# A merged first stage for adjacency, router and shared experts, with the context rotation in the experts' stage

## The chip, the cores and the metric

One core of a Trainium2 chip runs the whole program. The time is device microseconds from one launch; three runs of the kernel before are given by their median. 0.3% is about 6 us here.

## The reference

The program computes two layers on x (4 x 512 x 512, f32) with a context ctx (4 x 512 x 128). Each of four blocks adds to x what it makes of the layer-normalised x:

```
x = x + blend(ctx, norm(x))      # similarity of ctx rows, top 153 of 512 kept, sigmoid, symmetrised, blended
x = x + moe(norm(x))             # 8 experts of 352, the best 2 of a row; shared expert of 704: silu(x sw1) * (x sw3) @ sw2
x = x + attention(norm(x), ctx)  # 16 heads, keys and values from the rotated context
x = x + ffn(norm(x))             # 2048 wide
```

In the blend, a row's threshold is its 153rd largest similarity; `A = sigmoid(sim) * (sim >= threshold)`, and `(1 - g) * norm(x) + g * (A + A.T) / 2` is added. The router is `softmax(x gate_w)`, its two largest. The attention's weights are folded ahead of time, head by head, into `wqc`, `wvo` and `wkr` (they don't depend on x).

## The kernel before

Rows of x stay in SBUF as 16 tiles of 128 rows (`keep.x`), four tiles to a batch. Matmuls that have to be exact are made of f16 halves: a matrix is split into high and low half, and `split_matmuls` (L149) issues three f16 matmuls for one product (lines L153, L154, L155). Each stage is a block in which every engine has its own program, in order, with semaphores between the engines, and a barrier at its end. The stages in order:

- `stage_adjacency` (L204), a loop over four batches. VectorE searches the threshold (`search`: four probes that count on 128x512 tiles, L510; a recount, L542; masked maxima, L552 and L554; `bisect` only if that fails), masks (L606), scales x (L618), adds A and its transpose (L622, L627), takes statistics and normalises rows (L120). TensorE makes the similarities of the next batch (L650, L655), folds four heads' weights a batch (L673, L677, L680), transposes A (L699) and the normalised rows (L144). ScalarE copies out of PSUM. GpSimd makes the low halves of the head weights (L393 to L395) and rotates two context pieces a batch (L401 to L406), eight in all. SP loads two heads ahead into double buffers and stores the folded weights, the rotated context (`kvs`) and zeros into scratch memory. The router's scores (matmuls of 8 columns) follow at the end.
- `stage_router` (L720), 16 tiles at once: two best experts of each row, softmax, and each row's place in the list sorted by expert. ScalarE normalises the rows again (L780), SP loads the first shared weights.
- `stage_ffn` as "f0" (L1120 on): the shared experts in two groups of 384 columns (352 used), each over four batches; for each block of 128 columns 12 gate and 12 up matmuls, then down. GpSimd meanwhile scatters every row twice to scratch (`scatter`, L1819, 32 indirect DMAs).
- `stage_experts` (L885): 39 tiles of 128 rows in sorted order. GpSimd splits the experts' weights (L973, L974, L976), three pieces for each of eight experts, and loads the next ones.
- `stage_combine` (L1357), `stage_attention` (L1415) and `stage_ffn` as "f1".

What orders the work is the text of each engine's program: there is no scheduler. The barrier between stages waits for all engines.

## Time and profile before

| | us |
|---|---|
| median of three runs | 1987.84 (1987.56 to 1992.77) |
| the profiled execution's own time | 1992.16 |
| its span, first to last instruction | 1990.5 |
| TensorE matmuls busy | 1727.4 (87%) |
| VectorE busy | 1135.2 (57%) |
| ScalarE busy | 692.0 (35%) |
| GpSimd busy | 476.8 (24%) |

The profile is of one execution. Busy shares are averages over stages with different limits, so they are to be read by stage; a matmul's busy time overlaps that of the next, so a stage in which TensorE works without a gap shows close to its whole length. A wait is put down to whichever event came last before the instruction.

### The profile page before, as it was taken

The page shows a single profiled execution, that of the slowest core. Times are in us where ns is not written, and L with a number is a line of the kernel's source. Part 1 is how long each engine was busy: PE and PEld are TensorE (multiplying, and loading weights), DVE is VectorE, ACT ScalarE, POOL GpSimd, SP SyncE. Part 2 cuts the span into 40 slices and gives each one's busy share as a digit, 9 for nine tenths or more (in the row PEclk, how much of TensorE's full clock was granted, in tenths as well). Part 3 has the DMA queues.
Part 4 walks back from the last instruction along what each step waited for, and adds up shares of the span by engine and source line. Part 5 has one row for each costly group of instructions (what it writes and reads, how often), then busy time and mean ns, then how long its engine had stood idle before and what let it go on. Part 6 is the DMA issues. An engine that isn't in the chain of part 4 may idle for free. (4 is left out here: it accounts for less than half of the span.)

```text
span 1990.5 us, 29469 instructions
## 1 busy us (share of the span) xinstructions
PE 1727.4 (87%) x10324; PEld 863.7 (43%) x10325; DVE 1135.2 (57%) x2382; ACT 692.0 (35%) x1422; POOL 476.8 (24%) x530
## 2 busy tenths in 40 slices
PE   6355429998899993599999999999969999999999
PEld 3233314443566661244444444444435444444444
DVE  6889873433222223587888888777756334333332
ACT  3233341101223331466666666666623111111100
POOL 2234336000777301332432332222200000000000
PEclk7666659999999996899999999999989999999999
DMA  7346236000545324300000000000030000100001
GB/s 244 116 161 203 86 144 243 1 1 32 175 165 173 116 79 140 135 12 1 28 17 1 22 22 1 1 1 1 2 127 22 22 22 22 43 1 1 1 27 59
DMA packets 68245, 132.81 MB, mean 67 GB/s; under 512 B 14880, under 2 KB 25376, under 8 KB 66592
## 3 DMA queue, kind: packets, MB, share of 16 engines
q1 hardware_dynamic: 54960, 86.93, 12.8%
q0 software_dynamic: 9456, 36.97, 5.5%
q10 hardware_dynamic: 3712, 7.34, 1.0%
q8 instruction: 74, 1.21, 0.2%
q14 instruction: 43, 0.35, 0.1%
HBM read 89.01 MB, written 42.21 MB: 66 GB/s over the span
## 5 line engine op out<-in xcount | busy, mean ns | idle before, releaser
L1502 POOL TENSOR_SCALAR p<-p,rinv 128x512 f32<-128x512 f32 x256 | 185.1, 736 | 434.0 <-DVE rinv L1715 434.0
L1205 ACT ACTIVATE f_silu<-f_psG 128x512 f32<-128x512 f32 x88 | 52.5, 597 | 553.5 <-PE f_psU L155 553.5
L1254 DVE SCALAR_TENSOR_TENSOR f_silu<-f_psU,f_silu 128x512 f32<-128x512 f32 x88 | 60.8, 691 | 311.0 <-ACT f_silu L1205 311.0
L1645 ACT ACTIVATE p<-psS,nmx 128x512 f32<-128x512 f32 x256 | 173.7, 683 | 137.2 <-DVE nmx L1719 137.1
L1724 DVE TENSOR_TENSOR pT<-psT,pT 128x512 f16<-128x512 f32 x256 | 174.6, 683 | 49.5 <-ACT pT L1638 49.4
L1638 ACT ACTIVATE pT<-psT 128x512 f16<-128x512 f32 x256 | 138.9, 594 | 82.3 <-PE psT L1545 79.8
L1719 DVE TENSOR_REDUCE nmx<-psS 128x1 f32<-128x512 f32 x256 | 163.7, 680 | 3.7 <-PE psS L1531 1.8
L153 PE MATMUL f_psD<-f_w,f_hT 128*128 128x512 f16 x352 | 133.4, 379 | 0.0
L154 PE MATMUL f_psD<-f_w,f_hT 128*128 128x512 f16 x352 | 133.4, 379 | 0.0
L155 PE MATMUL f_psD<-f_w,f_hT 128*128 128x512 f16 x352 | 133.4, 379 | 0.0
L1239 DVE SCALAR_TENSOR_TENSOR x<-f_psD,x 128x512 f32<-128x512 f32 x96 | 65.1, 688 | 97.3 <-PE f_psD L155 97.3
L1518 PE MATMUL psQK<-xT_later,wqc 128*128 128x512 f16 x384 | 96.5, 389 | 15.5 <-DVE K L1700 15.5
L1531 PE MATMUL psS<-K,Q 64*128 64x512 f16 x768 | 106.6, 383 | 1.0 <-ACT p L1645 1.0
L1545 PE MATMUL psT<-ident,p 64*128 64x64 f32 x2048 | 91.9, 230 | 16.4 <-DVE pT L1724 16.3
L153 PE MATMUL f_psG<-xT_later,f_w 128*128 128x512 f16 x256 | 98.0, 383 | 8.6 <-DVE xT_later L133 8.6
L1545 PEld LDWEIGHTS psT<-ident,p 64*128 64x128 f32 x2048 | 75.1, 139 | 68.2 <-issue 59.8
L1568 PE MATMUL psO<-wvo,cx 128*128 128x512 f16 x256 | 97.1, 379 | 1.9 <-DVE cx L1706 1.9
L153 PE MATMUL psC<-pT,kvs 128*128 128x512 f16 x256 | 98.6, 385 | 0.0
L154 PE MATMUL f_psG<-xT_later,f_w 128*128 128x512 f16 x256 | 98.0, 383 | 0.0
L155 PE MATMUL f_psG<-xT_later,f_w 128*128 128x512 f16 x256 | 98.0, 383 | 0.0
L154 PE MATMUL psC<-pT,kvs 128*128 128x512 f16 x256 | 97.6, 381 | 0.0
L155 PE MATMUL psC<-pT,kvs 128*128 128x512 f16 x256 | 97.5, 381 | 0.0
(295 smaller groups left out, 3639.7 us busy)
## 6 DMA issues: line engine op xcount, KB each, us to landing
e_raw<-in_w_e POOLq DMA_DIRECT2D x19, 768.0 KB, 4.7
f_raw<-in_w SPq DMA_DIRECT2D x12, 1024.0 KB, 4.8
expert_inputs<-zeros SPq DMA_DIRECT2D x8, 1280.0 KB, 8.3
e_x<-expert_inputs SPq DMA_DIRECT2D x39, 256.0 KB, 2.7
expert_outputs<-e_y SPq DMA_DIRECT2D x39, 256.0 KB, 2.0
f_raw<-in_w_s SPq DMA_DIRECT2D x6, 768.0 KB, 6.3
x<-in_x SPq DMA_DIRECT2D x4, 1024.0 KB, 9.3
r_wq<-in_wq SPq DMA_DIRECT2D x16, 256.0 KB, 2.7
```

The costliest lines, as they stand in the source:

```text
L153: nc.tensor.matmul(out, lhs(0), rhs(0), start=i == 0, stop=False)
L154: nc.tensor.matmul(out, lhs(0), rhs(1), start=False, stop=False)
L155: last = nc.tensor.matmul(out, lhs(1), rhs(0), start=False, stop=i == n - 1)
L1502: nc.gpsimd.tensor_scalar(p32[n % 2][h][:, :], p32[n % 2][h][:, :], rinv[:, n % 2, h:h + 1], 1.0, ALU.mult, ALU.mult).then_inc(s_norm, 1)
L1518: last = nc.tensor.matmul(psQK[:, :], *all_mm[i], start=i == 0, stop=i == len(all_mm) - 1)
L1531: last = nc.tensor.matmul(psS[h][:, :], Q[p % 2][rows, i, t * P:(t + 1) * P], K[p % 2][rows, j, :], start=(i, j) == (0, 0), stop=(i, j) == ...
L1545: last = nc.tensor.transpose(psT[part][:, (h * NT + l) * R:(h * NT + l + 1) * R], p32[n % 2][h][rows, l * P:(l + 1) * P], keep.ident[rows, ...
L1568: nc.tensor.matmul(psO[t % 2][:, :], cs(0), ws(0), start=k == 0, stop=False)
L1638: nc.scalar.activation(half_of(n, part, 0), turned_half(part), ACT.Copy).then_inc(s_thi, 1)
L1645: nc.scalar.activation(p32[i][h][:, :], psS[h][:, :], ACT.Exp, bias=nmx[:, i, h:h + 1], accum_out=rsum[:, i, h:h + 1]).then_inc(s_exp, 1)
L1719: nc.vector.tensor_reduce(nmx[:, n % 2, h:h + 1], psS[h][:, :], AX.X, ALU.max, negate=True).then_inc(s_max, 1)
L1724: nc.vector.tensor_tensor(half_of(n, part, 1), turned_half(part), half_of(n, part, 0), ALU.subtract).then_inc(s_tlo, 1)
```

## The change

`stage_adjacency`, `stage_router` and the "f0" run of `stage_ffn` become one block, `stage_first`. In step b of its loop, which is written out, each engine does batch b of the adjacency, the four heads that go with it, and the shared experts of batch f = b - 1; the last batch's shared experts run behind the loop, beside the router.

- The shared experts' 704 hidden columns are five blocks of 128 and the last 64 gate columns and 64 up columns in one mixed block (`MIX`, computed second). All their weights stay in SBUF (`SharedWeights`), split in six pieces during the first batch. One PSUM bank holds the gate block (`psG`), two the up blocks.
- Products, the mixed block's low half and the additions to x are VectorE's; the high halves ScalarE's; five low halves a batch GpSimd's (VectorE's in the last batch).
- The low halves of the head weights go from GpSimd to VectorE (`folded_low`). x is scaled (`scaled`) and rows are normalised (`normed`) on ScalarE.
- Head weights have one buffer each in place of two, refilled in three parts, each after its last reader: `load_folded`, `load_query`, `load_kr`. Zeros are stored one piece a head from the seventh head on; the experts' first weights are loaded at heads 12 and 13.
- The context rotation stands in `stage_experts` on GpSimd behind its last weight split; its buffers are the two raw weight buffers cut in thirds.

```diff
@@ -201,164 +201,263 @@
...
+class SharedWeights:
...
+    HID, FULL = 2 * HV, 5
+    REST = HID - FULL * P
...
+        self.up = [sc.sb(f"s_w{m}", [P, 2, KD, self.HID], FP16) for m in range(2)]
+        self.mixed = sc.sb("s_mixed", [P, 2, KD, 2 * self.REST], FP16)
+        self.down = sc.sb("s_w2", [P, 2, self.FULL + 1, D], FP16)
...
+    MIX = 1
...
+        xT = [sc.sb(f"xT0_{i}", [P, KD, 2, S], FP16) for i in range(2)]
+        rows = sc.sb("A_then_rows", [P, T, D])
...
+        stage = [rows[:, t:t + 3, :].rearrange("p t n -> p (t n)") for t in (8, 12)]
...
+        psA, psG = sc.ps("f_psA"), sc.ps("f_psG")
+        psU = [sc.ps(f"f_psU{i}") for i in range(2)]
+        psD = [sc.ps(f"f_psD{i}") for i in range(2)]
+        psT = [sc.ps(f"f_psT{i}") for i in range(2)]
...
+            def load_folded(h):
+                upto(sp, s_vps, h)
+                sp.dma_start(r_kcq[:, :, :], d["kcqT"][h, :, :].rearrange("(t p) k -> p t k", p=P)).then_inc(s_ra, 16)
+                sp.dma_start(r_qr[:, :, :], d["wqr"][h, :, :].rearrange("(t p) r -> p t r", p=P)).then_inc(s_ra, 16)
+                sp.dma_start(r_kckv[:, :], d["kckv"][h, :, :]).then_inc(s_ra, 16)
+                sp.dma_start(r_wo[:, :], d["woT"][ds(h * P, P), :]).then_inc(s_ra, 16)
+
+            def load_query(h):
+                upto(sp, s_pps, h)
+                sp.dma_start(r_wq[:, :], d["wq1"][ds(h * P, P), :]).then_inc(s_rq, 16)
+
+            def load_kr(h):
+                upto(sp, s_plo, h)
+                sp.dma_start(r_kr[:, :], d["wkr"][h, :, :]).then_inc(s_rk, 16)
+
...
+            for h in range(H):
+                b, hh = h // NT, h % NT
+                if hh == 0 and b >= 1 and b + 1 < B:
+                    load_ctx(b + 1)
+                if h + 1 < H:
+                    load_folded(h + 1)
+                if h % 2 == 0 and h >= 2:
+                    store_pair(h // 2 - 1)
+                if h + 1 < H:
+                    load_query(h + 1)
+                if hh == 1 and 1 <= b and b + 1 < B:
+                    load_x(b + 1, s_x)
+                if h >= 6 and h < 6 + E:
+                    store_zeros(h - 6)
+                if h in (12, 13):
+                    expert_load(sp, e_raw, s_eraw, d["w13_e"], d["w2_e"], h - 12)
+                if h + 1 < H:
+                    load_kr(h + 1)
...
+            def hidden(f, p):
+                j = full(p)
+                pool.wait_ge(s_hhi, 6 * f + p + 1)
+                nc.gpsimd.tensor_tensor(hT[:, j, 1, :], sg[p % 3][:, :], hT[:, j, 0, :], ALU.subtract).then_inc(s_hlo, 1)
...
-                        nc.gpsimd.tensor_tensor(st_q[pp][:, :, 1, e, :], c_q[:, :, :], st_q[pp][:, :, 0, e, :], ALU.subtract)
-                        nc.gpsimd.tensor_tensor(st_v[pp][:, e, 1, :], c_vo[:, :], st_v[pp][:, e, 0, :], ALU.subtract)
-                        nc.gpsimd.tensor_tensor(st_k[pp][:, 1, e, :], c_kr[:, :], st_k[pp][:, 0, e, :],
-                                                ALU.subtract).then_inc(s_plo, 1)
...
-                        nc.gpsimd.tensor_tensor(craw[:, :], craw[:, :], cos[:, :], ALU.mult)
-                        nc.gpsimd.tensor_tensor(crot[:, :], crot[:, :], sin[:, :], ALU.mult)
-                        pool.drain()
-                        nc.gpsimd.tensor_tensor(rope[:, :], craw[:, :], crot[:, :], ALU.add).then_inc(s_rope, 1)
...
+                load_piece(i)
+            pool.wait_ge(s_slo, 4)
+            for m in range(2):
+                last = nc.gpsimd.tensor_copy(sw.mixed[:, :, :, m * sw.REST:(m + 1) * sw.REST],
+                                             sw.up[m][:, :, :, sw.FULL * P:sw.HID])
+            last.then_inc(s_mix, 1)
+            for f in range(B - 1):
+                for p in range(6):
+                    if p != MIX:
+                        hidden(f, p)
+
...
+            pool.wait_ge(s_zst, 16 * E)
+            pool.wait_ge(s_place, 1)
+            for t in range(T):
+                for c in range(2):
+                    nc.gpsimd.indirect_dma_start(scratch.xs[:, :], bass.IndirectOffsetOnAxis(keep.place[:, c, t:t + 1], 0),
...
+            def silu(f, p):
+                if f < 0:
+                    return
+                a.wait_ge(s_g, 6 * f + p + 1)
+                low_of(a, f, p - 3)
+                q = slice(0, sw.REST) if p == MIX else slice(0, P)
+                nc.scalar.activation(sg[p % 3][q, :], psG[q, :], ACT.Silu, scale=1.0 / SC).then_inc(s_silu, 1)
+
...
+            def normed(b):
+                a.wait_ge(s_rstd, b + 1)
+                for n in range(NT):
+                    nc.scalar.activation(rows[:, 4 * b + n, :], keep.x[:, 4 * b + n, :], ACT.Identity,
+                                         bias=shift2[:, n:n + 1], scale=rstd2[:, n:n + 1]).then_inc(s_xn, 1)
+
...
+                f, h, more = b - 1, 4 * b, b + 1 < B
+                scores(f)
+                scaled(b)
+                silu(f, 0)
+                wc_out(h)
+                if b == 0:
+                    piece(0)
+                prepared(h)
                 if more:
...
+            def hidden(f, p):
+
+                if f < 0:
+                    return
+                v.wait_ge(s_silu, 6 * f + p + 1)
+                if p == MIX:
+                    r = sw.REST
+                    nc.vector.scalar_tensor_tensor(sg[p % 3][0:r, :], psG[r:P, :], 1.0 / SC, sg[p % 3][0:r, :],
+                                                   ALU.mult, ALU.mult).then_inc(s_h32, 1)
+                else:
+                    n = 5 * f + full(p)
+                    v.wait_ge(s_u, n + 1)
+                    nc.vector.scalar_tensor_tensor(sg[p % 3][:, :], psU[n % 2][:, :], 1.0 / SC, sg[p % 3][:, :],
+                                                   ALU.mult, ALU.mult).then_inc(s_h32, 1)
...
+            def folded_low(h):
+                e = h % 2
+                v.wait_ge(s_phi, h + 1)
+                nc.vector.scalar_tensor_tensor(st_q[:, :, 1, e, :], psA[:, WQ:WQ + KD * R].rearrange("p (k r) -> p k r", k=KD),
+                                               SC, st_q[:, :, 0, e, :], ALU.mult, ALU.subtract)
+                nc.vector.scalar_tensor_tensor(st_v[:, e, 1, :], psT[e][:, :], SC, st_v[:, e, 0, :], ALU.mult, ALU.subtract)
+                nc.vector.scalar_tensor_tensor(st_k[:, 1, e, :], r_kr[:, :], SC, st_k[:, 0, e, :], ALU.mult,
+                                               ALU.subtract).then_inc(s_plo, 1)
+
...
+                if b == 0:
+                    low_piece(0)
+                probed(b, 1)
+                if b == 0:
+                    low_piece(1)
+                hidden(f, 0)
+                folded_low(h)
+                probed(b, 2)
+                hidden(f, 1)
+                if b == 0:
+                    low_piece(2)
+                probed(b, 3)
+                hidden_low(f, MIX)
+                hidden(f, 2)
+                folded_low(h + 1)
+                if b == 0:
...
+                    low_piece(4)
+                eights(b, (2, 3))
+                folded_low(h + 2)
+                picked(b)
+                hidden(f, 4)
+                masked(b)
...
+            def down(f, t):
+                if f < 0:
+                    return
+                upto(pe, s_acc, 4 * f + t - 1)
+                if t == 0 and f + 2 < B:
+                    pe.wait_ge(s_sim, 4 * (f + 2) + 4)
+                if t == 1 and f + 1 < B:
+                    pe.wait_ge(s_badread, f + 2)
+                cols = slice(t * P, (t + 1) * P)
+                for p in range(6):
...
+                folded(h + 3)
+                gate(f, 5)
+                folded_query(h + 3)
+                up(f, 5)
+                turned(b, 0)
+                turned(b, 1)
+                down(f, 0)
+                turned(b, 2)
+                turned(b, 3)
+                down(f, 1)
+                down(f, 2)
+                normed(b, 0)
+                normed(b, 1)
+                down(f, 3)
+                normed(b, 2)
+                normed(b, 3)
+            f = B - 1
...
+            hidden(f, 0)
...
+            nc.vector.tensor_copy(keep.place[:, :, :], placef[:, :, :]).then_inc(s_place, 1)
+            hidden(f, 1)
+            hidden_low(f, 0)
+            for p in range(2, 6):
+                hidden(f, p)
...
+            third = [raw[i // 3][:, i % 3 * S:i % 3 * S + S] for i in range(6)]
+            cos, sin, same, turned = third[0], third[1], third[2:4], third[4:6]
...
+            for n in range(2 * B):
+                q, st = n % 2, st_c[n % 2]
+                pool.wait_ge(s_tab, 32 * (n // B + 1))
+                pool.wait_ge(s_rin[q], 32 * (n // 2 + 1))
+                nc.gpsimd.tensor_tensor(same[q], same[q], cos, ALU.mult)
+                nc.gpsimd.tensor_tensor(turned[q], turned[q], sin, ALU.mult)
+                pool.drain()
+                nc.gpsimd.tensor_tensor(same[q], same[q], turned[q], ALU.add).then_inc(s_rot, 1)
+                if n == B - 1:
+                    rope_tables(1)
+                pool.drain()
+                if n >= 2:
+                    pool.wait_ge(s_cst[q], 16 * (n // 2))
+                nc.gpsimd.tensor_copy(st[:, 0, :], same[q])
+                pool.drain()
+                nc.gpsimd.tensor_tensor(st[:, 1, :], same[q], st[:, 0, :], ALU.subtract).then_inc(s_rot, 1)
+                pool.wait_ge(s_rot, 2 * n + 2)
+                pool.dma_start(scratch.kvs[n, :, :], st[:, :, :].rearrange("p l n -> p (l n)")).then_inc(s_cst[q], 16)
+                if n + 2 < 2 * B:
+                    rope_in(n + 2)
...
-            with ExitStack() as c1:
-                s1 = Scope(nc, c1)
-                keep.normed(s1, "ffn0")
-                gate_w = s1.sb("gate_w_split", [P, KD, 2, E], FP16)
-                mv1, rstd1 = s1.sb("mv1", [P, B * NT, 2]), s1.sb("rstd1", [P, B * NT])
-                s8 = s1.sb("router_scores8", [P, B * NT, E])
-                stage_adjacency(nc, keep, d, scratch, gate_w, mv1, rstd1, s8)
-                xn = s1.sb("xn_rows", [P, B * NT, D])
-                s_rows = s1.sem("rows_scattered")
...
+            stage_first(nc, keep, d, scratch, e_raw, s_eraw)
+            stage_experts(nc, keep, d, scratch, e_raw, s_eraw)
```

Three places of the printed order. VectorE, second batch, from the recount's maxima to the picking; before, `rest` and `eight` are those of the search and nothing else stands between them:

```order
L552 SCALAR_TENSOR_TENSOR rest<-hit,sim 128x512
L554 MAX eight<-rest 128x8
L552 SCALAR_TENSOR_TENSOR rest<-hit,sim 128x512
L554 MAX eight<-rest 128x8
L552 SCALAR_TENSOR_TENSOR rest<-hit,sim 128x512
L554 MAX eight<-rest 128x8
L552 SCALAR_TENSOR_TENSOR rest<-hit,sim 128x512
L554 MAX eight<-rest 128x8
L556 TENSOR_SCALAR off<-cur 128x4
L558 TENSOR_TENSOR pick<-place,off 128x32
```

and now, with a product (`s_silu<-f_psU,s_silu`) and the low halves of a head's weights (`st_q`, `st_v`, `st_k`) in between:

```order
L804 SCALAR_TENSOR_TENSOR rest<-hit,sim 128x512
L806 MAX eight<-rest 128x8
L689 SCALAR_TENSOR_TENSOR s_silu<-f_psU,s_silu 128x512
L804 SCALAR_TENSOR_TENSOR rest<-hit,sim 128x512
L806 MAX eight<-rest 128x8
L804 SCALAR_TENSOR_TENSOR rest<-hit,sim 128x512
L806 MAX eight<-rest 128x8
L712 SCALAR_TENSOR_TENSOR st_q<-f_psA,st_q 128x4x64
L714 SCALAR_TENSOR_TENSOR st_v<-f_psT,st_v 128x512
L715 SCALAR_TENSOR_TENSOR st_k<-r_kr,st_k 128x64
L809 TENSOR_SCALAR off<-cur 128x4
L811 TENSOR_TENSOR pick<-place,off 128x32
```

Behind it, picking waits for what ScalarE and TensorE do for the head. TensorE at the end of a batch, before (`ps_T<-ident,A` transposes A, `ps_T<-ident,rest` the normalised rows):

```order
L655 MATMUL ps_sim<-KT,QT 128x512 x2
L654 ISA
L655 MATMUL ps_sim<-KT,QT 128x512
L654 REGISTER_ALU
L655 MATMUL ps_sim<-KT,QT 128x512
L699 MATMUL ps_T<-ident,A 128x128 x16
L704 REGISTER_ALU
L144 MATMUL ps_T<-ident,rest 128x128 x8
L144 MATMUL ps_sim<-ident,rest 128x128 x8
```

and now, in the second batch (`s_h` is the mixed block's hidden part, `f_psD` the down products of the batch before):

```order
L1078 MATMUL f_psT<-ident,A_then_rows 128x128 x8
L1148 MATMUL f_psD<-s_w,s_hT 128x512 x3
L1144 MATMUL f_psD<-s_w,s_h 128x512 x2
L1148 MATMUL f_psD<-s_w,s_hT 128x512 x12
L1078 MATMUL f_psT<-ident,A_then_rows 128x128 x8
L1148 MATMUL f_psD<-s_w,s_hT 128x512 x3
L1144 MATMUL f_psD<-s_w,s_h 128x512 x2
L1148 MATMUL f_psD<-s_w,s_hT 128x512 x15
L1144 MATMUL f_psD<-s_w,s_h 128x512 x2
L1148 MATMUL f_psD<-s_w,s_hT 128x512 x12
L1089 MATMUL f_psT<-ident,A_then_rows 128x128 x8
```

The down products of one batch stand between the transposes of the next. GpSimd right behind its last weight split in the experts' stage, where nothing stood before the stage's end:

```order
L1345 DMA e_raw<-in_rope_cos 128x512
L1346 DMA e_raw<-in_rope_sin 128x512
L1349 DMA e_raw<-in_ctx_both 128x512
L1350 DMA e_raw<-in_ctx_rot 128x512
L1349 DMA e_raw<-in_ctx_both 128x512
L1350 DMA e_raw<-in_ctx_rot 128x512
L1360 TENSOR_TENSOR e_raw<-e_raw 128x512
L1361 TENSOR_TENSOR e_raw<-e_raw 128x512
L1363 TENSOR_TENSOR e_raw<-e_raw 128x512
L1369 CAST st_c<-e_raw 128x512
L1371 TENSOR_TENSOR st_c<-e_raw,st_c 128x512
L1373 DMA kvs_scratch<-st_c 128x1024
```

The tables, the first pieces, then three operations, a cast and a subtraction for each of eight pieces have come behind the last split.

## Rows read from the trace of the kernel before

**Rows 1.** The page's 40 slices of the span: TensorE's busy tenths, its granted clock.

```profile
PE   6355429998899993599999999999969999999999
PEclk7666659999999996899999999999989999999999
```

**Rows 2.** Busy time by stage; columns: length, engines (instructions), clock, DMA share, GB/s.

```profile
0.00:278.20 278.20, 135.84 (x632) 90.36 (x633) 230.68 (x662) 87.76 (x188) 93.96 (x121) 0.66 0.49 161
278.20:294.96 16.76, 1.20 (x4) 0.93 (x4) 12.68 (x94) 12.98 (x19) 0.98 (x5) 0.50 0.37 141
294.96:490.20 195.24, 189.27 (x864) 85.08 (x864) 74.76 (x110) 23.96 (x31) 33.79 (x32) 0.97 0.17 64
490.20:761.00 270.80, 251.91 (x1560) 159.37 (x1560) 70.34 (x120) 80.06 (x159) 131.64 (x84) 0.97 0.42 140
```

**Rows 3.** The same for first, second and last batch of the adjacency stage.

```profile
20.40:83.40 63.00, 33.83 (x110) 21.98 (x110) 54.55 (x165) 20.13 (x45) 17.41 (x23) 0.62 0.51 167
83.40:149.30 65.90, 31.32 (x110) 20.78 (x110) 58.65 (x165) 21.12 (x46) 22.81 (x24) 0.66 0.44 145
...
215.00:276.20 61.20, 25.73 (x234) 21.11 (x234) 53.32 (x142) 17.99 (x39) 27.63 (x30) 0.58 0.42 143
```

**Rows 4.** Timeline, TensorE at the start of the shared experts: start, us, instruction.

```profile
300.36 0.63 PE L154 MATMUL f_psG<-xT_ffn,f_w 128*128 128x512 f16 x1
300.79 0.63 PE L155 MATMUL f_psG<-xT_ffn,f_w 128*128 128x512 f16 x1
```

**Rows 5.** Groups by line, adjacency: xcount, busy us, mean ns, idle before and releaser.

```profile
L394 POOL TENSOR_TENSOR st_v<-c_vo,st_v 128x512 f16<-128x512 f32 x16 | 20.4, 1274 | 0.0
...
L606 DVE SCALAR_TENSOR_TENSOR A<-sim,lo_t,A 128x512 f32<-128x512 f32 x16 | 18.2, 1195 | 5.6 <-issue 5.6
...
L618 DVE TENSOR_SCALAR x<-x,fa,fb (+1 forms) x16 | 9.3, 643 | 0.7 <-issue 0.6
...
L120 DVE TENSOR_SCALAR rest<-x,ln_meanvar,ln_rstd 128x512 f32 (+1 forms) x16 | 7.6, 542 | 0.0
```

**Rows 6.** Groups by line, shared experts, VectorE.

```profile
L1239 DVE SCALAR_TENSOR_TENSOR x<-f_psD,x 128x512 f32<-128x512 f32 x32 | 21.8, 688 | 22.5 <-PE f_psD L155 22.5
...
L1178 DVE SCALAR_TENSOR_TENSOR f_w<-f_raw,f_w 128x1536 f16<-128x1536 f32 x6 | 10.3, 1751 | 3.7 <-ACT f_w L1174 3.7
```

**Rows 7.** Timeline, first batch: VectorE's first two probes; TensorE's head products.

```profile
20.47 0.75 DVE L510 TENSOR_SCALAR_CACHE_REDUCE hit<-sim,cur 128x512 uint8 x1 [0.29 <-issue]
...
25.06 0.74 DVE L510 TENSOR_SCALAR_CACHE_REDUCE hit<-sim,cur 128x512 uint8 x1
...
17.23 1.08 PE L677 MATMUL ps_vo<-r_wo,r_kckv 128*128 128x512 f32 x2
...
28.24 1.28 PE L680 MATMUL ps_wq<-wc,r_wq 128*128 128x64 f32 x8
```

**Rows 8.** DMA issues: count, KB each, us from issue to landing.

```profile
expert_inputs<-zeros SPq DMA_DIRECT2D x8, 1280.0 KB, 8.3
...
r_kr<-in_wkr SPq DMA_DIRECT2D x16, 32.0 KB, 3.0
```

**Rows 9.** Timeline, VectorE in the router's stage, its last instruction.

```profile
292.55 0.18 DVE L862 CAST place_in_experts<-placef 128x32 uint32<-128x32 f32 x1
```

**Rows 10.** Timeline, GpSimd, first and last of 32 scatters.

```profile
295.73 1.11 POOL L1819 DMA_INDIRECT expert_inputs<-xn_rows,place_in_experts  x1 [16.22 <-POOLq L722]
...
337.62 1.36 POOL L1819 DMA_INDIRECT expert_inputs<-xn_rows,place_in_experts  x1 [0.30 <-issue]
```

**Rows 11.** Timeline, GpSimd: a rotation's first step; a weight load's issue; the last split.

```profile
263.89 1.27 POOL L401 TENSOR_TENSOR craw<-craw,cos 128x512 f32<-128x512 f32 x1 [4.71 <-DMA crot<-in_ctx_rot]
...
656.86 0.60 POOL L882 DMA_DIRECT2D e_raw<-in_w_e  x1 [0.29 <-POOL e_w L976]
...
667.51 3.10 POOL L976 TENSOR_TENSOR e_w<-e_raw,e_w 128x1536 f16<-128x1536 f32 x1 [0.16 <-issue]
```

**Rows 12.** Timeline, TensorE, first batch, the transposes after a wait.

```profile
77.22 1.94 PE L144 MATMUL ps_T<-ident,rest 128*128 128x128 f32 x8 [9.35 <-DVE rest L120]
```

1057 lines of the change are left out of this document (617 added, 440 removed).

## The prediction

> **What bounds the kernel now.** I read the page's slices first, then the busy time by stage, then groups by line, then the timeline. The slices show TensorE at 80% or more from the seventh slice to the fifteenth, but at 60% or less in the first six, where its clock digit is 5 to 7 [rows 1]; those six, 50 us each, are what is rewritten, with the three and a half behind them. By stage: adjacency with router scores 278.2 us, the router 16.8, the shared experts 195.2, the experts 270.8 [rows 2]. In the first, VectorE is the fullest (230.68 of 278.20 us), TensorE has 135.84 and a granted clock of 0.66; in the third TensorE has 189.27 of 195.24 at 0.97 and VectorE 74.76. So two stages with opposite limits stand one behind the other. A later batch takes 65.9 us, 58.65 of it VectorE's [rows 3]. What the change is worth is read from the time at which the experts' stage starts, 490.2 us now; nothing behind that is rewritten but GpSimd's rotation.
>
> **TensorE's work.** Shared experts before: 864 matmuls of 512 columns in 189.27 us [rows 2], 0.219 us each. After: 704 hidden columns packed as five full blocks and one mixed block of 64+64: 11 blocks of 12 matmuls and 4 x 17 down, 200 for a batch, 800 in all: 43.8 us a batch. The adjacency's own TensorE work is 31.32 us at clock 0.66 [rows 3], so 20.7 at full clock, with the router's small matmuls about 22. Together 66 us a batch at 2.4 GHz. At 1.2 GHz one f16 matmul follows the other by 0.43 us (300.36 to 300.79) [rows 4]: 85.4 + 41 + 3 = 129.
>
> **VectorE's work, a batch after the first.** From 58.65 [rows 3]: minus the scaling of x (9.3 us in four batches) and the LayerNorm rows (7.6), both now ScalarE's [rows 5]: -4.2. Plus the low halves of the head weights, which GpSimd loses: four times a 256-, a 512- and a 64-column instruction; a 512-column one that reads PSUM takes 0.688 [rows 6], so 1.3 each, 5.2. Plus six products, one low half (mixed block) and four takes of the previous batch: 11 x 0.69 = 7.6. The mask took 1.195 us on average while its kind takes 0.69 elsewhere [rows 5, 6]: that is GpSimd in the way. GpSimd had 22.81 us in such a batch [rows 3] and keeps five subtractions of at most 1.27 (its 512-column one, [rows 5]): I take back 2 us (bounds 0 and 5: all excess of the mask alone is 2.0 a batch, and the small operations show more). Sum 65.3.
> By the Trainium skill, SBUF — State Buffer, section "SBUF: two separate sides", VectorE and GpSimd share one port pair as an exclusive lock held for a whole instruction. If each of the five subtractions met a VectorE instruction with two SBUF inputs, 6.4 us would be lost again and the gain of 2 would be a loss of about 1; the mean of the mask agrees with the rule.
>
> **Hand-overs.** VectorE's queue is in order and now waits for TensorE and ScalarE inside the search, where it waited for nobody. I laid the printed orders of TensorE, ScalarE and VectorE of one batch side by side, counting from the batch's start, with a gate or up block at 2.6 us, a head's folded product 1.6 (0.6 to the wide one and 1.0 of it) and its query part 1.1, and a probe of the search 4.6 (20.47 to 25.06) to 5 [rows 7]:
> - TensorE is through scores, block 0 and head h's query part at 9.6; VectorE takes product 0 at 9.6 and that head's low halves at 11. No wait.
> - TensorE's gate block 2 can't start before VectorE has read the mixed block out of the only gate bank, after the third probe, at 17.9: TensorE idles some 4 us. Then gate, folded, up: 24.9; VectorE, ready at 23.4, waits 1.6 for its third product.
> - Head h+1's query part ends at 25.9, ScalarE has its high halves at 27.3, VectorE waits another 1.6.
> - Count, the eights, product 3 bring VectorE to 38; head h+2 is ready at 41.2: 3.2.
> - Picking and masking end at 48; head h+3, which TensorE may fold only once head h+2's low halves are taken, is ready at 50.3: 2.3. Its rotary part is loaded on SP's queue behind a store of zeros of 1280 KB that takes 8.3 us to land, where a load of that kind takes 3.0 [rows 8]: 1.5 more in two or three of the heads.
> - The end of a batch (transposes, normalised rows, halves, one PSUM pair for all) costs some 4, as it does today.
>
> Sum 14.2; so 79 us a batch. Bounds: 4 (nothing but the end of the batch) and 30 (each hand-over twice as late). I take 14 since it comes from the order itself. The last batch lacks the next one's statistics; today that saves 4.7 us (61.2 against 65.9, [rows 3]), so 74.
>
> **First batch.** It started at 20.4 and ended at 83.4 [rows 3]. Six low halves of shared weights come on VectorE: 1.75 for 1536 columns [rows 6], 1.6 for 1408, 10. Head weights +5.2, scaling and rows -4.2, contention -2: ends at 92. ScalarE's six high halves hide behind VectorE. The head weights' single buffers, refilled in three parts, cost nothing: heads are 9 us apart or more, a refill lands in about 3 [rows 8]; without that cover a late refill would cost up to 3 us a head. So the last batch is normalised at 92 + 79 + 79 + 74 = 324.
>
> **Tail.** Scores and their copy 2.5. The router's VectorE chain runs from the stage's start at 278.2 to 292.73 [rows 2, 9], 14.5; in it stand one product (0.7) and a wait of 2.3, since TensorE reaches the count matmuls only behind three shared blocks. Places are ready at 344. The scatter begins at 295.73 and its 32nd is issued by 338.98 [rows 10], 43.2 for 32; landing 2.5: **390**. TensorE beside it: it idles until VectorE takes the mixed block after the places (344.7), then eight blocks (21, slow clock at first +2.5) and 68 down matmuls (15), with waits 386. The scatter, hidden under the shared experts today, is the new end of the stage. The rows that are scattered are no longer normalised in the router's stage; ScalarE does it batch by batch.
>
> **Experts.** Same work, 270.8 us. The rotation leaves the first stage, where ScalarE waited for it. On GpSimd it now follows the last weight split, which ends at 670.6 [rows 11]. One piece: three operations of 1.27, a cast and a subtraction of at most as much, three DMA issues of 0.6 [rows 11], drains 0.6, together 8.8; eight of them 70, first loads 6, last store 2.5: 78.5 us, 749 on today's scale, while the experts' stage ends at 761 [rows 2]. Hidden by 12; a piece of 10.5 would end 2 us late. Those 78.5 us of GpSimd lie beside VectorE work that is mostly read from PSUM, with TensorE the bound: nothing. ScalarE has 21.12 us a batch today [rows 3]; six Silus, six casts, a table load and eight scalings of 0.7 make it some 35 of 79: nothing. Later stages: no change.
>
> **Sum.** Stage end 490.2 -> 390: -100. Against the profiled execution: span 1990.5 -> 1890, own time 1992.16 -> 1892. The median of the three runs, 1987.84, is 4.3 lower: **1888**.
>
> **Rivals.**
> - *Hand-overs twice as dear* (+16 in each of three batches). For: eight of them a batch, all queues in order, one gate bank. Against: TensorE has 13 us to spare in 79. Gives 1936.
> - *VectorE sets the pace*: no hand-over but the end of the batch, 69 us a batch, first batch 88. For: VectorE was 89% busy in a batch and little waited for. Against: TensorE's 66 has to fit exactly. -34 up to the last batch (64): 1854.
> - *Slower than before: TensorE keeps 1.2 GHz in the merged batches.* Batches of 131 at least: 92 + 393, tail 90 (176 f16 matmuls at 0.43 us, and the router): stage end 575, +85: 2073. It decides once more than about half of the merged batches is at 1.2 GHz (a batch of 112 gives 490). For: that very stage was granted 0.66 today, and transposes that follow 9.35 us of idle TensorE take 1.94 us for eight [rows 12]. Against: TensorE had half of the time idle there; slices 10 and 11 with busy digit 8 have clock digit 9 [rows 1], and my longest gap is 4 us in place of 9. The Trainium skill, TensorE: Matmul & The Clock Gate, section "HAM oscillation — how this bites in real kernels", says that a kernel whose matmul groups are parted by waits falls back to half rate each time; by that rule this rival's time would be the one.
> - *The rotation sticks out*: pieces of 12 us, 14 us late: 1902. For: its DMAs are written by the engine that computes.
> - *No change*: the scatter or the head loads hold the stage until 485 or so; I see no row for it.
>
> **Chances.** Forecast 0.60 (its own range 1864 to 1914: contention, hand-overs of 8 to 22 us); dear hand-overs 0.20; VectorE's pace 0.10; rotation 0.05; no change 0.02; slow clock 0.03. The range, down to most of VectorE's pace and well into the dear hand-overs: 1852 to 1932. A measurement of this kernel tells about 0.3% (6 us) from nothing. Faster 0.95, same 0.02, slower 0.03.
>
> **What would show it.** The first write of the experts' stage near 390; batches of VectorE 79 us apart with VectorE above 80% busy; granted clock above 0.85 from 92 to 324; 32 scatters between 344 and 388 with TensorE's last down matmul shortly before their end; GpSimd's last store to the context scratch before the experts' last one; attention and the last stage as long as today. Wrong if a batch takes 90 us or more, if the clock there is still near 0.66, or if the gather of the combine stage waits for GpSimd.

## The result, and the profile after

| | us |
|---|---|
| kernel after, median of four runs | 1912.43 (1909.58 to 1916.04) |
| kernel before, median of four runs | 1988.07 (1987.56 to 1992.77) |
| ratio after to before | 0.9615, 95% interval 0.9594 to 0.9637 |
| profiled execution after: own time, span | 1912.1, 1910.4 |

The change saves 76 us where 100 were forecast. From profiled execution to profiled execution it is 1992.16 to 1912.1, 80 us, so 20 us of work or waiting are to be found; the other 4 are the distance of the profiled execution of before from its median, which I had carried over and which the kernel after doesn't show.

The page's slices of the kernel after. From the third slice to the ninth TensorE is busy for 60 to 80%, where the first six slices of before had 20 to 60%; its clock digits there are 8, 9 and one 7 in place of 6 and 5 [rows 1]:

```profile
PE   5478768769999936999999999999979999999999
PEclk7599899879999967999999999999989999999999
```

Busy time by stage: first stage up to the last normalised half, router, scatter, experts, combine. The columns are those of [rows 2].

```profile
0.00:343.00 343.00, 241.85 (x1184) 128.22 (x1185) 231.42 (x713) 118.72 (x211) 36.87 (x61) 0.85 0.40 127
343.00:362.20 19.20, 11.28 (x88) 5.68 (x88) 13.42 (x96) 4.78 (x7) 0.97 (x5) 0.81 0.00 0
362.20:409.00 46.80, 38.26 (x164) 16.66 (x164) 9.96 (x15) 5.09 (x10) 31.64 (x33) 0.90 0.47 180
409.00:681.80 272.80, 253.06 (x1560) 159.54 (x1560) 70.33 (x120) 80.80 (x160) 190.83 (x152) 0.96 0.50 166
```

The experts' stage starts at 409 in place of 490; 390 was forecast. So 19 of the 20 us lie ahead of it, and they are there at 343.0 already, where the last batch was to be normalised at 324. The four batches:

```profile
90.20:175.20 85.00, 68.97 (x358) 35.56 (x358) 56.62 (x180) 28.88 (x55) 5.92 (x5) 0.91 0.34 110
175.20:262.90 87.70, 70.42 (x358) 36.37 (x358) 56.75 (x181) 28.91 (x55) 5.93 (x5) 0.90 0.41 134
262.90:343.00 80.10, 61.83 (x346) 32.87 (x346) 52.10 (x155) 24.59 (x46) 5.79 (x5) 0.91 0.36 119
```

The first ends at 90.2 (92 was forecast). The merged ones take 85.0, 87.7 and 80.1 us, where 79, 79 and 74 were forecast. To be seen beside the lengths: VectorE is busy for 56.7 us in a batch, not 65.3, so it is idle for 28 to 31, not for 14. Both terms of my sum were off, in opposite directions. (Where a window's length less VectorE's busy time is called idle below, it holds the short drains of its small operations too.)

**Where VectorE waits.** The timeline of VectorE in the second batch, at the first operation of each of its four heads (idle before it, and who ended that):

```profile
106.35 0.42 DVE L712 SCALAR_TENSOR_TENSOR st_q<-f_psA,st_q 128x256 f16<-128x256 f32 x1 [5.19 <-ACT st_k L557]
123.36 0.42 DVE L712 SCALAR_TENSOR_TENSOR st_q<-f_psA,st_q 128x256 f16<-128x256 f32 x1 [1.17 <-ACT st_k L557]
141.41 0.42 DVE L712 SCALAR_TENSOR_TENSOR st_q<-f_psA,st_q 128x256 f16<-128x256 f32 x1 [6.99 <-ACT st_k L557]
150.79 0.42 DVE L712 SCALAR_TENSOR_TENSOR st_q<-f_psA,st_q 128x256 f16<-128x256 f32 x1 [2.56 <-ACT st_k L557]
```

I had 0, 1.6, 3.2 and 2.3. It is the first and the third head that are late. Each time ScalarE, which makes their high halves, had waited itself (its timeline):

```profile
97.45 0.22 ACT L545 ACTIVATE wc<-f_psA 128x64 f32<-128x64 f32 x1
105.30 0.38 ACT L554 ACTIVATE st_q<-f_psA 128x256 f16<-128x256 f32 x1 [7.63 <-DMA wkr_scratch<-st_k]
...
140.37 0.38 ACT L554 ACTIVATE st_q<-f_psA 128x256 f16<-128x256 f32 x1 [3.97 <-DMA wkr_scratch<-st_k]
```

The releaser is a store, not TensorE: the other thing that ScalarE needs from TensorE for this head, its query part, was done at 101.2. SyncE's queue shows why the store is late:

```profile
97.80 0.38 SPq L380 DMA_DIRECT2D r_kcq<-in_kcqT  x1
...
99.28 0.43 SPq L383 DMA_DIRECT2D r_wo<-in_woT  x1
99.76 1.24 SPq L395 DMA_DIRECT2D wqc_scratch<-st_q  x1
101.04 0.43 SPq L396 DMA_DIRECT2D wvo_scratch<-st_v  x1
101.52 0.50 SPq L398 DMA_DIRECT2D wkr_scratch<-st_k  x1
```

The halves of the last pair of heads were ready when VectorE had taken them, before 68. But the store of the pair (`store_pair`) stands on SyncE's queue behind `load_folded` of the next head, and that waits until TensorE has folded this head (97.8). The store is issued 2 us later still, and ScalarE goes on 3.8 us after the issue of its last part (101.52 to 105.30). `prepared` of an even head writes the staging tile that this store reads, and there is one such tile where the kernel before had two. So TensorE's fold of head h now releases the store of heads h-2 and h-1, whose landing releases ScalarE's copies of head h.

The delay spreads. While VectorE stands there, it hasn't read the mixed block out of the gate bank, and TensorE is idle before gate block 2 (its timeline):

```profile
105.18 0.38 PE L155 MATMUL f_psG<-xT,s_mixed 128*128 128x512 f16 x1
113.19 0.58 PE L153 MATMUL f_psG<-xT,s_w 128*128 128x512 f16 x1 [7.63 <-DVE s_silu L684]
113.57 0.63 PE L154 MATMUL f_psG<-xT,s_w 128*128 128x512 f16 x1
...
115.70 0.49 PE L153 MATMUL f_psG<-xT,s_w 128*128 128x512 f16 x1
116.03 0.38 PE L154 MATMUL f_psG<-xT,s_w 128*128 128x512 f16 x1
```

In the two later merged batches this wait is 7.88 and 11.67 us:

```profile
198.25 0.59 PE L153 MATMUL f_psG<-xT,s_w 128*128 128x512 f16 x1 [7.88 <-DVE s_silu L684]
...
286.22 0.58 PE L153 MATMUL f_psG<-xT,s_w 128*128 128x512 f16 x1 [11.67 <-DVE s_silu L684]
```

In the last one TensorE is through the mixed block 3.7 us earlier in the batch, while VectorE comes no sooner: it has no queries and keys of a next batch to make (1.8 us), and all matmuls of its first gate block follow each other by 0.22 us, where nine of them took 0.43 in the other two batches (1.9 us).

**Where VectorE's 9 us went.** Groups by line and shape, batch 83.43 to 149.39 of before (first fence) and batch 175 to 263 of after (second): count, busy us, mean ns.

```profile
L606 DVE SCALAR_TENSOR_TENSOR A<-sim,lo_t,A 128x512 f32<-128x512 f32 x4 | 5.0, 1295 | 1.0 <-issue 1.0
L552 DVE SCALAR_TENSOR_TENSOR rest<-hit,sim 128x512 f32<-128x512 uint8 x4 | 3.5, 886 | 0.1
L538 DVE COPY_PREDICATED cur<-miss,nxt 128x4 f32<-128x4 uint32 x4 | 2.0, 491 | 0.3
```

```profile
L849 DVE SCALAR_TENSOR_TENSOR A_then_rows<-sim,lo_t,A_then_rows 128x512 f32<-128x512 f32 x4 | 2.7, 746 | 0.0
L804 DVE SCALAR_TENSOR_TENSOR rest<-hit,sim 128x512 f32<-128x512 uint8 x4 | 2.7, 679 | 0.1
L790 DVE COPY_PREDICATED cur<-miss,nxt 128x4 f32<-128x4 uint32 x4 | 0.7, 166 | 0.7 <-issue 0.4
```

The three rows give back 2.2, 0.8 and 1.3 us; six more kinds of small operation, whose means fell the same way (one of 128x4 from 1146 to 164 ns), some 4.2. Together 8.5 where I took back 2, so 6.5 of the 8.6 us. The other 2 are in the way I added: busy time counts the overlap of two neighbours once, and I added the new operations at their full length. All groups of VectorE sum to 64.4 us in the batch of before and 64.7 in that of after, its busy time is 58.7 and 56.75. GpSimd is busy 5.9 us in a merged batch, 22.81 in one of before [rows 3]; how much of the 8.5 comes from that is tested below.

### The profile page after: what moved, and what is told of

It reads as the page before. It is cut to its first block and busy times, and to the rows that moved or that the text cites. A ratio compares the mean times of both kernels' runs of the same rounds, so it can differ in the third digit from the quotient of the medians.

```text
span 1910.4 us, 28904 instructions
## 1 busy us (share of the span) xinstructions
PE 1697.3 (89%) x10260; PEld 838.9 (44%) x10261; DVE 1071.8 (56%) x2338; ACT 695.9 (36%) x1412; POOL 476.2 (25%) x538
## 5 line engine op out<-in xcount | busy, mean ns | idle before, releaser
L1603 ACT ACTIVATE f_silu<-f_psG 128x512 f32<-128x512 f32 x64 | 38.2, 597 | 398.2 <-PE f_psU L155 398.2
L1652 DVE SCALAR_TENSOR_TENSOR f_silu<-f_psU,f_silu 128x512 f32<-128x512 f32 x64 | 44.2, 691 | 218.4 <-ACT f_silu L1603 218.4
L1966 PE MATMUL psO<-wvo,cx 128*128 128x512 f16 x256 | 97.1, 379 | 1.9 <-DVE cx L2104 1.9
L155 PE MATMUL psC<-pT,kvs 128*128 128x512 f16 x256 | 97.8, 382 | 0.0
L153 PE MATMUL f_psU<-xT_later,f_w 128*128 128x512 f16 x256 | 97.1, 379 | 0.0
L154 PE MATMUL f_psU<-xT_later,f_w 128*128 128x512 f16 x256 | 97.0, 379 | 0.0
L1967 PE MATMUL psO<-wvo,cx 128*128 128x512 f16 x256 | 97.0, 379 | 0.0
L1968 PE MATMUL psO<-wvo,cx 128*128 128x512 f16 x256 | 97.0, 379 | 0.0
```

What stands on the lines that cost most here:

```text
L153: nc.tensor.matmul(out, lhs(0), rhs(0), start=i == 0, stop=False)
L154: nc.tensor.matmul(out, lhs(0), rhs(1), start=False, stop=False)
L155: last = nc.tensor.matmul(out, lhs(1), rhs(0), start=False, stop=i == n - 1)
L1966: nc.tensor.matmul(psO[t % 2][:, :], cs(0), ws(0), start=k == 0, stop=False)
```

## Experiments

All times are medians; each set shares its runs of the kernel before (1988.0 to 1988.6), and the kernel after is 1912.4.

**Stores ahead of loads.** In SyncE's program:

```diff
-                if h + 1 < H:
-                    load_folded(h + 1)
                 if h % 2 == 0 and h >= 2:
                     store_pair(h // 2 - 1)
+                if h + 1 < H:
+                    load_folded(h + 1)
```

> Edit: SyncE's queue gives a finished pair of heads' weights to its scratch store ahead of the next head's loads, not behind them. Theory A (the store stands behind loads that wait until TensorE has folded the next head, and ScalarE can't write the only staging tile before the store has landed): VectorE's waits for the first and third head of a merged batch, 5.2 to 5.4 and 7.0 to 7.9 us, fall to about 1.5 and 3; TensorE's idle time before gate block 2, 7.6 us, falls to about 4; each merged batch gets 8 us shorter; 1912 becomes about 1889. Theory B (TensorE's own order and the one gate bank set the time of the heads): the waits move elsewhere, under 3 us a batch are won, 1903 or more.

Measured 1880.91 (1876.5 to 1883.38), ratio to before 0.9448 (0.9433 to 0.9463), 31 us less: theory A, with a third more than the 23 us it gave. In the second batch ScalarE copies the first head at 99.26, the waits of VectorE at the four heads are

```profile
100.30 0.42 DVE L712 SCALAR_TENSOR_TENSOR st_q<-f_psA,st_q 128x256 f16<-128x256 f32 x1 [1.17 <-ACT st_k L557]
117.41 0.42 DVE L712 SCALAR_TENSOR_TENSOR st_q<-f_psA,st_q 128x256 f16<-128x256 f32 x1 [1.17 <-ACT st_k L557]
131.38 0.42 DVE L712 SCALAR_TENSOR_TENSOR st_q<-f_psA,st_q 128x256 f16<-128x256 f32 x1 [2.91 <-ACT st_k L557]
139.41 0.42 DVE L712 SCALAR_TENSOR_TENSOR st_q<-f_psA,st_q 128x256 f16<-128x256 f32 x1 [0.53 <-ACT st_k L557]
```

and batches take 75.3, 74.8 and 72.6 us with VectorE's work unchanged (56.7). What I had missed is the fourth head, whose wait falls too (4.5 us in the third batch of after), and TensorE's clock, 0.95 in place of 0.90.

**Two staging tiles.** The same wait removed from the other side: `st_q`, `st_v` and `st_k` twice, used by pairs in turn, the queue left as it is.

```diff
-                    upto(a, s_wst, 48 * (h // 2))
+                    upto(a, s_wst, 48 * (h // 2 - 1))
```

> Edit: SyncE's queue stays as it is (the pair's store behind the next head's loads), but the heads' low and high halves get a second staging tile, so that ScalarE waits for the store of the pair before the last. If the late store was what held the first and third head, this gives what the other order of the queue gave: 1881 (1876 to 1886). If the order of the loads and stores on the queue mattered in itself, 1895 or more.

Measured 1882.04 (1877.38 to 1884.83), ratio 0.9465 (0.945 to 0.948), the same as with the other order. Two independent edits of one dependence agree to 1 us, so the late store is shown to be the cause of these 31 us. This run shows something else that the late store had hidden. The next head's rotary weights are issued right behind the zeros, and ScalarE now waits for them, in two heads (SyncE's and ScalarE's timelines):

```profile
133.47 0.46 SPq L402 DMA_DIRECT2D expert_inputs<-zeros  x1
133.99 0.55 SPq L391 DMA_DIRECT2D r_kr<-in_wkr  x1
...
140.46 0.38 ACT L554 ACTIVATE st_q<-f_psA 128x256 f16<-128x256 f32 x1 [0.89 <-DMA r_kr<-in_wkr]
...
216.29 0.38 ACT L554 ACTIVATE st_q<-f_psA 128x256 f16<-128x256 f32 x1 [1.82 <-DMA r_kr<-in_wkr]
```

ScalarE goes on 6.5 us after the load's issue at 133.99; in the kernel after a load of this kind takes 2.6 (median).

**Rotary weights ahead of the zeros.**

```diff
+                if h + 1 < H:
+                    load_kr(h + 1)
                 if h >= 6 and h < 6 + E:
                     store_zeros(h - 6)
...
-                if h + 1 < H:
-                    load_kr(h + 1)
```

> Edit: a head's rotary weights are loaded ahead of the store of zeros on SyncE's queue. The forecast's term (1.5 us in two or three heads of a batch, since the load comes behind a store of 1280 KB): 3 to 10 us faster in all. Rival: those weights are there before the folded ones in any case, or the head is held by another wait; no change (within 3 us of 1912).

Measured 1912.06 (1907.52 to 1918.36): nothing. My term of 1.5 us for a load behind 1280 KB of zeros costs nothing in this kernel: at the first and the third head ScalarE's wait ends with the store of the pair, in this run too. It is hidden rather than absent, as the run with two staging tiles shows (0.89 and 1.82 us).

**The mixed block read earlier.** VectorE reads it before its third probe:

```diff
-                probed(b, 2)
                 hidden(f, 1)
+                probed(b, 2)
```

> Edit: VectorE reads the mixed block out of the gate bank before its third probe of the search instead of after it. Theory B (the one gate bank sets the batch): TensorE's idle 7.6 us before gate block 2 falls to 3 to 4, VectorE's waits of 0.9, 2.1 and 1.2 us behind it go, 3 to 4 us a batch, 1901. Theory A (stores behind loads): VectorE waits up to 1 us more for the mixed block, the first head's wait of 5.3 us stays as it is, the third head's wait takes up most of what is won; at most 1 us a batch, 1909 to 1913.

Measured 1896.67 (1894.33 to 1898.12), ratio 0.9534 (0.9517 to 0.9551): 16 us less, more than theory B gave and against what theory A gave. The merged batches take 83.5, 81.8 and 73.7 us; most is won in the last two. The waits at the first and third head are still there (6.22 and 7.20 in the second batch), those of 0.9 and 2.1 us for the mixed block's low half and the third product are gone, and so is the second head's 1.17. So the gate bank is a second wait in its own right, not the shadow of the first. The gain grows from batch to batch (1.5, 5.9, 6.4). TensorE's wait before gate block 2, which was 7.63, 7.88 and 11.67 us, is 4.61, 5.06 and 5.38 now:

```profile
273.38 0.59 PE L153 MATMUL f_psG<-xT,s_w 128*128 128x512 f16 x1 [5.38 <-DVE s_silu L684]
```

That is 3.0, 2.8 and 6.3 us less, which is the gain of the last batch. In the middle one VectorE's waits at the third and fourth head fall too (7.86 and 4.52 to 5.70 and 2.95), in the first they rise (6.99 and 2.56 to 7.20 and 3.29). Why these two batches differ stays open.

**Both orders.**

> Both order edits at once: the pair's store ahead of the next loads, and the mixed block read before the third probe. If the two hold different waits (stores: the first and third head; gate bank: 4.3 us of hand-overs in the middle of the batch), merged batches of 75 us fall by 3 to 4 each and 1881 becomes 1868 to 1872. If TensorE, with 66 of 75 us busy and some 5 us of waits at a batch's end, becomes the bound, at most 1 to 2 a batch are won: 1875 to 1879.

Measured 1868.7 (1863.05 to 1870.28), ratio 0.939 (0.9372 to 0.9408): 44 us less than after, as the first case gave, and within 1 us of the fastest time here. Its merged batches:

```profile
88.60:160.90 72.30, 66.03 (x358) 34.70 (x358) 57.50 (x180) 29.06 (x55) 5.90 (x5) 0.96 0.41 130
160.90:232.50 71.60, 65.56 (x358) 34.55 (x358) 57.52 (x181) 29.03 (x55) 5.83 (x5) 0.98 0.51 164
232.50:300.40 67.90, 60.28 (x346) 32.37 (x346) 53.34 (x154) 24.67 (x46) 5.76 (x5) 0.97 0.39 128
```

Now TensorE is busy 66 of 72 us, as worked out for full clock, and VectorE idle for 15. That this is the size I had given the hand-overs confirms nothing: I had it beside 65.3 us of VectorE's work, and here TensorE has next to no idle time left.

**The Silu of the mixed block earlier on ScalarE**, on top of both orders:

```diff
                 prepared(h)
+                silu(f, 1)
+                hidden(f, 0)
                 if more:
                     projected(b + 1, 0)
                     projected(b + 1, 1)
-                hidden(f, 0)
...
-                silu(f, 1)
```

> Edit: the two order edits together (1869) and the Silu of the mixed block ahead of the copies of Q and K and of the first hidden block on ScalarE. VectorE waits 2.7 us for that Silu in the version with both edits. If this wait is on the path, it falls to about 1 and each merged batch gets 1 to 2 us shorter: 1863 to 1866. If ScalarE's later copies of Q and K only delay the next batch's scores: 1868 to 1872.

Measured 1868.28 (1864.99 to 1871.12), no change. VectorE's wait there is 2.73 us as before: ScalarE itself waits 3.30 us for TensorE's block ahead of this Silu, so ScalarE's order wasn't in the way.

**GpSimd busier.** Each subtraction of a batch four times:

> Edit: each of GpSimd's five subtractions of a batch is done four times over, so that GpSimd is busy some 23 us of a merged batch as it was before the change. If GpSimd's work costs VectorE much (over 8 us a batch were given back by the change where 2 were forecast): VectorE's busy time in a batch rises from 55 to between 59 and 64 us, its means of the mask (0.743) and of the eights' first step (0.679) rise, and the time by 0 to 15 us, since VectorE now has idle time to lose. If only some 2 us hang on GpSimd: busy time 55 to 57, time within 3 us of 1912.

Measured 1941.22 (1939.38 to 1944.22), 29 us more, out of both ranges. VectorE's busy time in the first two merged batches went from 56.7 to 62.3 and 61.5, as the first theory gave. The mask's mean, which it had rise, stayed (0.742); the addition to x rose instead (0.746 to 1.194), and the eights' first step (0.679 to 0.834). But the time grew by more, since the low halves of the hidden blocks come late:

```profile
168.12 1.44 PE L1151 MATMUL f_psD<-s_w,s_hT 128*128 128x512 f16 x3 [7.42 <-POOL s_hT L459]
...
170.45 1.60 DVE L911 SCALAR_TENSOR_TENSOR x<-f_psT,gam,x 128x512 f32<-128x512 f32 x2 [6.75 <-PE f_psT L1081]
```

VectorE's wait there was 1.82 us in the kernel after. To part the two, GpSimd's extra work was put behind the release and on tiles of its own:

```diff
                 ... hT[:, j, 0, :], ALU.subtract).then_inc(s_hlo, 1)
+                for _ in range(3):
+                    nc.gpsimd.tensor_tensor(spare16[:, :], spare[:, :], spare[:, :], ALU.subtract)
+                    pool.drain()
```

> Edit: behind each of its five subtractions of a batch GpSimd does three more of the same size on two spare tiles that nobody reads, after it has released the low half. So the down matmuls are less late than where the subtraction itself was done four times (1941). If that run's 30 us were half the sharing of SBUF with VectorE (its busy time 56.7 to 62 a batch) and half the late low halves: VectorE's busy time is 60 to 63 us a batch again, the last low half is late by up to 4 us as the queue of GpSimd is still behind, and the time is 1922 to 1934. If all hung on the late low halves: under 1917. If all hung on VectorE: 1938 or more.

Measured 1918.31 (1913.63 to 1922.13), 6 us more, below my range of 1922 to 1934. 16.2 us of GpSimd work a batch (5.9 to 22.1) add 3.6 us to VectorE's busy time (60.3 for 56.7), 0.22 us each. Part of them is lost in the waits for the heads (14.3 us in the third batch, 19.0 before). What reaches the time can be seen at the end of the batch. In the kernel after:

```profile
152.05 2.74 DVE L902 SCALAR_TENSOR_TENSOR x<-A_then_rows,gam,x 128x512 f32<-128x512 f32 x4
...
157.44 0.81 PE L1148 MATMUL f_psD<-s_w,s_hT 128*128 128x512 f16 x3 [1.41 <-POOL s_hT L456]
```

and in this run:

```profile
153.97 4.32 DVE L908 SCALAR_TENSOR_TENSOR x<-A_then_rows,gam,x 128x512 f32<-128x512 f32 x4
...
160.92 0.85 PE L1154 MATMUL f_psD<-s_w,s_hT 128*128 128x512 f16 x3 [3.20 <-POOL s_hT L458]
```

The last product stands on VectorE's queue behind these four additions, its halves behind the product, and TensorE's down matmuls behind the halves. The additions take 1.6 us longer and TensorE waits 1.8 us longer, in each of three batches, which accounts for 5.4 of the 6 us. GpSimd's own queue isn't behind there: it waits 3.2 us for ScalarE's high half. In the fourfold run TensorE waits 7.42 us there, 6.0 longer than in the kernel after, in each of the three batches: 18 of the 29 us. 3.9 of the 6.0 are the repeated subtractions ahead of the release.

This also bounds what GpSimd's absence gave. With 22.1 to 24.4 us of GpSimd work a batch again, VectorE's busy time rises by 3.6 to 6.0 us in the three runs with more of it (this one, the fourfold one and the next), not by the 8.5 that the rows of before and after differ by. Those runs have other GpSimd operations, at other places, than the kernel before had; that the rest of the 8.5 is GpSimd's too is not shown.

The same work in the version with both orders:

> Edit: both order edits (1869), and GpSimd does three more subtractions on spare tiles behind each of its five, as in the run that had 1918 in place of 1912. The extra work adds some 3.6 us to VectorE's busy time of a batch. With the long waits gone, VectorE has less idle time to hide it in: each of three batches gets 2 to 3.6 us longer, 1875 to 1880. If the waits at hand-overs still swallow it as before: up to 1875 (6 us or less).

Measured 1880.23 (1878.78 to 1882.05), at the upper end of the first range: 11.5 us more than 1868.7, twice as much for the same work. Its merged batches take 76.5, 73.8 and 69.3 us, VectorE busy 63.5, 61.3 and 57.1 where it was 57.5, 57.5 and 53.3. TensorE's wait for the last low half grows as in the other run (1.40 to 3.2 and 3.3 us), so about half of the 11.5 comes by that way. What GpSimd costs VectorE is hidden where VectorE waits anyway, and is paid where it doesn't.

**Half the scatters.** Only the first of each row's two copies is scattered; half of the experts' inputs are left out.

```diff
-                for c in range(2):
+                for c in range(1):
...
-            pool.wait_ge(s_rows, 32 * T)
+            pool.wait_ge(s_rows, 16 * T)
```

> Edit: only the first of each row's two copies is scattered to its expert, 16 scatters instead of 32; the second expert's inputs are left out. Forecast's step (the scatter ends the stage, TensorE's tail shortly before it): the last scatter is then down at 384, VectorE's last take at 398.3 ends the stage, the experts start at 401 to 402 in place of 409: 1904 to 1906. Rival (another thing ends the stage, such as the expert weights' load): 1912. If the scatter also slows the work beside it, under 1902.

Measured 1904.51 (1897.22 to 1906.98), 8 us less, inside the forecast's range of 1904 to 1906. In the profiled execution, the slowest of the four, the first operation of the experts' stage comes at 403.89, for 408.99 in the kernel after. VectorE's last addition behind the down matmuls ends the stage then, at 403.6; in the kernel after it ends at 402.0. So the scatter is the end of the stage, by 5 to 7 us. The other 1 to 3 us between the medians are not seen in this execution.

**A longer rotation.** In each piece cast and subtraction three times:

> Edit: in each of the eight pieces of the context rotation GpSimd does the cast and the subtraction three times over, some 4.1 us more a piece, 33 us in all. The rotation ended at 669.5 us (store landed) where the experts' stage ended at 681: if it is hidden by those 12 us and costs nothing else, the gather of the combine stage starts 33 - 12 = 21 us later and the time is 1933 (1929 to 1938). If GpSimd's work beside the experts slows TensorE's stage as well, over 1938. If the stage doesn't wait for the rotation, 1912.

Measured 1930.22 (1928.36 to 1938.07), 18 us more, inside the range for a rotation hidden by 12 us. The rotation's cover is finite, and about as long as I took it. The profiled execution was the slowest of the four; in it a piece was 4.6 us longer, not 4.1, and the gather started 25.9 us late, counted from the stage's start.

## Why the prediction was off

**The steps that held.** The limits: two stages with opposite ones, put side by side. TensorE's work, 66 us at full clock: 69 to 70 at a granted clock of 0.90 and 0.91, 66 where it is 0.96 to 0.98. The first batch, 92 for 90.2. The tail: 324 to 344 to 390 in the forecast, 20 and 46; 343.0 to 362.2 to 409.0 measured, 19.2 and 46.8. These are the first and the last scatter; from one to the next it is 1.29 us, where it was 1.35 [rows 10]:

```profile
363.05 1.42 POOL L503 DMA_INDIRECT expert_inputs<-A_then_rows,place_in_experts  x1 [17.40 <-DVE place_in_experts L1017]
...
403.15 0.97 POOL L503 DMA_INDIRECT expert_inputs<-A_then_rows,place_in_experts  x1 [0.30 <-issue]
```

Issuing took 41.1 us for 43.2, and the stage ended 4.9 us behind the last issue for 2.5. TensorE's last down matmul ended at 401.3, 7.7 us ahead of the stage's end (4 in the forecast). The rotation: GpSimd begins it at 587.0 and issues its last store at 666.9, which takes 2.4 to land, 82.5 us for 78.5, and the stage ends at 681.8, 12 us later, as forecast. The gather follows:

```profile
666.94 0.59 POOL L1373 DMA_DIRECT2D kvs_scratch<-st_c  x1 [0.29 <-POOL st_c L1371]
681.85 1.04 POOL L1783 DMA_INDIRECT y<-expert_outputs,place_in_experts  x1 [14.31 <-POOLq L1242]
```

From the experts' first operation to the gather it took 272.8 us for 271.6 of before; no experiment parts the 1.2 us (59 us of GpSimd more beside it, or another start of the weights).

**The step that failed: the hand-overs.** 14.2 us a batch forecast, 28 to 31 measured. By item: first head 0 forecast, 5.2 to 5.4 measured; third product 1.6 and 2.1; second head 1.6 and 1.2; third 3.2 and 7.0, 7.9 and, in the last batch, 3.6; fourth 2.3 and 2.6 to 4.5; rotary load behind zeros 1.5 and nothing; end of the batch 4 and 3.1 (more in the last). Not in the sum, but in its working: TensorE before gate block 2, 4 forecast and 7.6 to 11.7 measured. In the second batch the timeline puts 24.8 of VectorE's 28.4 idle us down to waits; the rest are the short drains, for which the sum had no term. I had laid the orders of TensorE, ScalarE and VectorE side by side, but not SyncE's, though the change took one of two staging tiles away and I had priced only the loads that share the queue ("The head weights' single buffers, refilled in three parts, cost nothing"). The loads cost nothing while the store was later than they were; the store in the other direction did cost. Taking that wait away gives 31 us, more than the 20 that were missing.

**The term that was mis-sized the other way: VectorE's work.** 65.3 forecast, 56.7 measured. I took back 2 us for GpSimd's absence, from the mask's mean alone, though I had noted that small operations show more; operations that both batches have became 8.5 us shorter, of which the runs with more GpSimd work bring back 3.6 to 6.0. Another 2 us are overlap that I had counted as work. In the batch of before, operations that take 0.15 to 0.17 us in the kernel after took 0.26 to 1.15 on average beside a GpSimd busy 22.81 us. The Trainium skill, SBUF — State Buffer, section "SBUF: two separate sides", has GpSimd and a VectorE instruction with two SBUF inputs or in a two-port mode exclude each other for a whole instruction. The trace agrees in kind: the mask, with two such inputs, took 1.295 us beside GpSimd and takes 0.746 now. The gain was not turned into a loss by the five subtractions that stay; the prediction's figure for that loss was wrong as well, since 6.4 us against a gain of 2 is 4.4, not about 1.

**Luck in the number.** Over three batches the idle time was 45 us longer than forecast and VectorE's work 25 us shorter, and the 20 us between them are the miss. Had VectorE's work been as forecast (65.3 us, and 60 in the last batch) with the idle time as measured, the time would have been some 1937, an estimate from these two sums, and outside my range of 1852 to 1932. So that 1912 lies inside is in part luck.

**The rivals.** In its mechanism the case that came about is the one of hand-overs twice as dear, at 1936, given 0.20; the lighter VectorE, which was the other rival's case, took more than half of it back. So the time lies between my forecast and that rival for a reason that neither of them named. TensorE at 1.2 GHz decided nothing: after the 7.63 us gap six matmuls run at 0.43 us, from 113.19 to 115.70, then 0.22, which costs 1.2 us; nine in the batch's first block run at 0.43 too (91.61 to 95.40, 1.9 us); the batch as a whole is granted 0.91. With the gaps cut to at most 1.6 us the batches have 0.96 to 0.98, and TensorE's busy time in a batch is 2 to 5 us shorter. The Trainium skill, TensorE: Matmul & The Clock Gate, section "HAM oscillation — how this bites in real kernels", has each group of matmuls start at half rate after such a wait. The trace agrees for that group, but a burst here is long enough to run mostly at the full rate.

**The signs.** Batches 79 us apart: no, 85, 88 and 80. VectorE above 80% busy: no, 65 to 67%. Clock above 0.85: yes, 0.90 and 0.91. Stage at 390: no, 409. Scatter and rotation: yes. Later stages: yes, 1228.6 us from the stage's end for 1229.5. None of the three signs of being wrong came: no batch took 90 us, the clock wasn't near 0.66, the gather didn't wait for GpSimd.

## What to carry to other kernels

When a change takes one of two buffers away, follow the buffer both ways: who refills it, and who has to have read it, and on which queue that reader stands behind what. A store that waits for nothing new is worth putting ahead of a load that does; here the swap of two steps is worth 31 us, and moving one more step 12 on top. When a time comes out near its forecast, check the terms one by one, since two errors can cancel. When two engines' work is put side by side, price the idle time by laying out every in-order queue, the DMA issuer's as well.

## What the runs showed of the hardware

- GpSimd's two-input operations on 128x512 cost VectorE 0.22 to 0.23 us of busy time for each us that they run (3.6 for 16.2) in five merged batches of two versions, and 0.36 in a sixth, with both engines on different tiles. What grows is VectorE's operations with two inputs from SBUF, where they meet GpSimd's (the addition to x from 0.746 to 1.14 us), and single small ones; probes (0.74), reads from PSUM (0.68) and statistics (0.68) stay as they are.
- The price of that in the kernel's time was 6 us where VectorE waited 28 to 31 us a batch and 11.5 us where it waited 15.
- A load of 32 KB issued 0.5 us behind a store of 1280 KB on the same queue ended 6.5 us after its issue; the median of such loads in the kernel after is 2.6.
- What stays open: why the earlier read of the mixed block wins more in the middle merged batch than in the first, how much of VectorE's 8.5 us is GpSimd's, and the 1.2 us of the experts' stage.
